# Constant products between TensorE's blocks, and the order of one expert's turn and one weight load in a gated MoE kernel

### Which function is being tuned?

```python
# x [4,256,256], context [4,256,128] (down), gate/up [4,256,256], w1 [8,256,1024], w2 [8,1024,256]
h = smooth_quant_linear(layernorm(x), guw)       # int8-like rounding by column and row maxima
gate, up = split(h, 2)
x = x + tanh(g_xattn) * smooth_quant_linear(silu(gate) * up, dw)
logits = layernorm(x) @ w_gate;  gates = softmax(logits);  idx1 = argmax(gates)
# place in the expert's queue by cumsum of the one-hot rows, kept if place < 128
h = gelu(dispatched @ w1[e]);  expert_out = h @ w2[e]
x = x + tanh(g_ffn) * combine(expert_out)
```

### Which lines change?

Four edits. (1) PE gets more of the constant products: one more behind `turn_w(0)`, one and two between the `turn2` blocks, one ahead of `product1(3)` and two behind it with a new helper that waits until DVE has read the bank (`fill_up`), six, six and five behind `turn4(0)`, `turn4(1)` and `turn4(2)`. (2) SP's `load_w1(3)` waits for the third gather (expert 3) instead of the first, and for `xgT_ready`, a wait that the following load had. (3) `slots_turn(2)` on PE moves from between the halves of `hidden(1, ...)` to behind `slot_gates`, and ACT's `turned(2)` behind `hidden_high(1, 1)`. (4) DVE's `expert_in(2)` moves from ahead of the five gate steps to behind `hidden_low(0, 1)`.

```diff
@@ sync
-            sp.wait_ge(rows_here[1], 16)
+            sp.wait_ge(rows_here[3], 16)
+            sp.wait_ge(xgT_ready, 1)
             load_w1(3)
-            sp.wait_ge(rows_here[2], 16)
-            sp.wait_ge(xgT_ready, 1)
             for e in range(4, E):
@@ scalar, loop over experts
-                if e + 1 < E:
+                if e + 1 < E and e != 1:
                     turned(e + 1)
                 hidden_high(e, 0)
                 gelu(e, 1)
                 hidden_high(e, 1)
+                if e == 1:
+                    turned(2)
@@ vector
             hidden_low(0, 0)
-            expert_in(2)
             link(nc.vector.tensor_reduce(zs[:], ex[:], AX, ALU.add))
...
             hidden_low(0, 1)
+            expert_in(2)
             split_low(1)
@@ tensor
+            def fill_up(b, n):
+
+
+                pe.wait_ge(gate_ready, b + 1)
+                pe.wait_ge(up_ready, b + 1)
+                fill(b, 0, n)
+
...
             turn_w(0)
-            fill(3, 0, 3)
+            fill(3, 0, 4)
             turn_x(0)
...
             turn2(0, 0)
+            fill(3, 0, 1)
             turn2(0, 1)
+            fill(3, 0, 2)
             turn2(1, 0)
...
             down_turn(3)
+            fill_up(1, 1)
             product1(3)
+            fill_up(2, 2)
             turn4(0)
+            fill(0, 1, 6)
             turn4(1)
+            fill(1, 1, 6)
             turn4(2)
+            fill(2, 1, 5)
             turn5(0)
...
                 hidden(e, 0)
-                if e + 1 < E:
+                if 1 < e < E - 1:
                     slots_turn(e + 1)
                 hidden(e, 1)
                 if e == 1:
                     slot_gates()
+                    slots_turn(2)
                 expert_out(e - 1)
```

### What does the profiler show before the change?

One profiled execution on the slowest core, in us unless ns is written; L12 is line 12 of the kernel. 1 busy time (PEld: TensorE's weight loads), 2 busy tenths in 40 slices (PEclk: granted clock), 3 DMA queues, 4 the chain that ended last, 5 costly groups with the idle time before them and its releaser, 6 DMA issues.

```text
span 118.2 us, 2177 instructions
## 1 busy us (share of the span) xinstructions
PE 99.9 (85%) x724; PEld 86.7 (73%) x724; DVE 82.7 (70%) x233; ACT 73.3 (62%) x159; POOL 57.3 (48%) x112
## 2 busy tenths in 40 slices
PE   1998698989447997989894999999999999999920
PEld 0384488788236986776693989899999989899810
DVE  1779995986963357996873999677785949577330
ACT  5065889989797445793964249577584849486000
POOL 6337898679767754393876601513050504022031
PEclk9999999999975559999999999999999999999996
DMA  2949999999291003220177899996999010101011
GB/s 108 304 85 349 387 346 375 310 399 300 76 317 37 0 22 148 96 89 0 47 238 299 263 374 411 357 389 253 404 332 331 0 37 0 44 0 50 0 44 44
DMA packets 14090, 22.66 MB, mean 192 GB/s; under 512 B 1287, under 2 KB 11527, under 8 KB 13056
## 3 DMA queue, kind: packets, MB, share of 16 engines
q1 hardware_dynamic: 13312, 20.46, 49.7%
q0 software_dynamic: 768, 2.07, 5.0%
HBM read 20.46 MB, written 2.10 MB: 191 GB/s over the span
## 4 chain that ended last, share of the span: by engine, by line
PE 54%; DVE 22%; DMA 9%; issue 6%; POOL 4%; POOLq 1%; SPq 1%; ACT 1%; DVEq 0%
PE bk L1393 20%; PE bk L1406 13%; PE bk L1408 6%; DMA gr<-out,gidx 5%; DMA x<-in_x 4%; PE bk L1308 3%; DVE am L750 3%; DVE am L722 2%; DVE wide_a L768 2%; PE bk L1298 2%; PE bk L1334 2%; DVE x L822 2%; PE bk L1379 1%; PE bk L1296 1%; DVE amd L775 1%
## 5 line engine op out<-in xcount | busy, mean ns | idle before, releaser
L483 POOL DMA_INDIRECT out<-xrow,sidx x8 | 11.3, 1412 | 37.2 <-DVE xrow L1149 31.0
L1393 PE MATMUL bk<-rows_w,w_sb 128*128 128x128 f32 x192 | 23.2, 275 | 0.3 <-DVE rows_w L973 0.3
L1406 PE MATMUL bk<-w2p,hh 128*128 128x512 f32 x64 | 23.3, 404 | 0.0
L1393 PEld LDWEIGHTS bk<-rows_w,w_sb 128*128 128x128 f32 x192 | 22.3, 192 | 0.9 <-DVE rows_w L973 0.7
L1408 PE MATMUL bk<-w2p,hl 128*128 128x256 f32 x64 | 17.9, 279 | 0.0
L576 ACT ACTIVATE w2p<-w_sb 128x1024 fp32r<-128x1024 f32 x12 | 12.0, 1046 | 6.3 <-PE bk L1408 6.3
L1137 DVE TENSOR_TENSOR hl<-bk,hh 128x512 fp32r<-128x512 f32 x16 | 11.0, 688 | 5.7 <-ACT hh L643 5.7
L1129 DVE TENSOR_TENSOR w2p<-w_sb,w2p 128x1024 fp32r<-128x1024 f32 x12 | 14.1, 1219 | 0.3
L1406 PEld LDWEIGHTS bk<-w2p,hh 128*128 128x128 f32 x64 | 12.0, 188 | 2.5
L636 ACT ACTIVATE bk<-bk 128x512 f32<-128x512 f32 x16 | 9.3, 581 | 6.1 <-PE bk L1393 6.1
L1408 PEld LDWEIGHTS bk<-w2p,hl 128*128 128x128 f32 x64 | 12.1, 189 | 0.0
(11 more groups left out here) (175 smaller groups left out, 228.8 us busy)
## 6 DMA issues: line engine op xcount, KB each, us to landing
w_sb<-in_w SPq DMA_DIRECT2D x12, 1024.0 KB, 6.1
x<-in_x SPq DMA_DIRECT2D x4, 256.0 KB, 3.7
cw<-in_ctx_gu SPq DMA_DIRECT2D x4, 256.0 KB, 5.5
cw<-in_w SPq DMA_DIRECT2D x1, 1024.0 KB, 5.6
out<-x SPq DMA_DIRECT2D x4, 256.0 KB, 2.0
x<-in_w SPq DMA_DIRECT2D x1, 1024.0 KB
wide_a<-in_w SPq DMA_DIRECT2D x1, 1024.0 KB, 5.0
wide_b<-in_w SPq DMA_DIRECT2D x1, 1024.0 KB, 8.2
```

The lines of the kernel that those rows point to most:

```text
L483: nc.gpsimd.indirect_dma_start(out_rows, bass.IndirectOffsetOnAxis(ap=sidx[:, e:e + 1], axis=0), yo[:, e % 2, :], None, bounds_check=B * T ...
L1393: ins = nc.tensor.matmul(HB[e % 2][:, m, (n % 4) * C:(n % 4 + 1) * C], wv[:, k, n * P:(n + 1) * P], xgT[:, e % B, k], start=(k == 0), stop ...
L1406: nc.tensor.matmul(YB[e % 2], hh[:, e % 2, n], w2p[:, e % 2, n].rearrange("p a d -> p (a d)"), start=(n == 0), stop=False)
```

### What were the times without the change?

| | |
|---|---|
| runs of before, median | 120.97 us (119.57 to 121.91, 3 runs) |
| profiled execution | 119.95 us, its span 118.2 us |
| mean granted TensorE clock | 0.948 |
| PE busy | 99.9 us (85%), 724 instructions |
| DVE / ACT / POOL busy | 82.7 / 73.3 / 57.3 us |
| DMA | 22.66 MB, mean 192 GB/s |
| chain that ended last | PE 54%, DVE 22%, DMA 9%, issue 6% |

### What did the forecast say?

It took PE at half clock behind `turn5(0)`, and lateness in the expert loop, as the bound: 119.95 - 3.8 (clock) - 1.7 (expert's turn) = 114.5 us, range 113.2 to 117.8 us.

### What happened to the run time?

| | before | changed |
|---|---|---|
| median, 4 executions each | 120.27 us (118.92 to 121.91) | 115.47 us (114.84 to 115.98) |
| profiled execution | 119.95 us, span 118.2 | 115.76 us, span 114.0 |
| mean granted clock in it | 0.948 | 0.995 |

A forecast was written before the change was run, and what follows sets the result against it.

The forecast's parts named there:

- What bounds the kernel: PE at half clock for 7.88 us from 36.48; in the expert loop, what is late at 64.85 us stays late.
- signs of being wrong: A 5 in the clock strip behind 28 us, `turn5(0)` past 36.8 us, or PE waiting at `hidden(3, 0)`.
- The fills around `turn4`: All 17 products behind the three `turn4` fit into PE's waits, 0.2 to 0.4 us to spare at full clock; cost 0.
- What they bring: Full clock from `turn5(0)` to `add_x(1)`: 4.0 us worked out, 3.8 taken for handovers; bounds 5.1 us and nothing.
- POOL's rounding: `round2(3)`, needed by `turn5(3)`, starts at 40.4 us and takes 1.1, leaving 0.4 us of room before PE needs it.
- The expert's turn: PE goes straight on before the third turn, so `expert_out(0)` starts earlier: 1.7 us gained, even with no faster gather.
- The weights: `load_w1(3)` goes out 3.9 to 7.1 us later, there by 71.7 at worst; `hidden(3, 0)` needs it at 75.6; cost 0.
- The sum: Whole kernel: 119.95 - 3.8 - 1.7 = 114.5 us, a span of 112.7.
- Rival A: Clock falls again near 40 us, among transposes behind the fills: 2.6 to 3.8 us lost, 117.1 to 118.3; chance 0.13.
- Rival B: Fills behind `turn4` do not hold the clock; it falls at 34.12 us as before: 119.4 us; chance 0.09.
- Rival C: The fills themselves run at half clock, already low when `turn4(0)` starts: 122.2 us, slower; chance 0.03.
- Rival D: A late third gather or weight load makes `hidden(3, 0)` wait, giving back the turn's gain: 116.2 us; chance 0.05.

The follow-up runs named there:

- third profile: The unmodified changed kernel, run and profiled again beside the kernel without the old products around `slots_turn(0)`: median 116.18 us.
- the larger dose: The changed kernel with 9, 9 and 8 products behind the three `turn4` instead of 6, 6 and 5: 115.56 us.
- the turn alone: The kernel before with the moved third turn, moved `expert_in(2)` and later weight load, without any new product: 117.62 us, ratio 0.993.
- the second profile: The unmodified changed kernel, run and profiled again beside the kernel without early products: median 115.55 us, profiled span 112.7 us.
- the leaner set: The changed kernel without the four early products, with 3, 3 and 2 behind the `turn4` and three more around `slots_turn(0)`: 115.67 us.
- bare_late: The changed kernel without the four old products around `slots_turn(0)` (three ahead, one behind): 116.58 us.

### Why was the prediction right, and what it missed?

**What bounds the kernel** was read rightly: half-speed PE behind `turn5(0)`, and the expert part after which nothing is made up. Both gains came where they were put. Two of the prediction's own signs of being wrong showed all the same: `turn5(0)` at 36.99 in the profiled execution, past 36.8, which was a late start and not the products (5.95 us behind `turn4(0)`), and a 5 in the strip behind 28 us, in the third profile.

**The fills around `turn4`** were costed at 0 and cost 0: 5.95 us from `turn4(0)` to `turn5(0)` before and after. The 0.2 us of cover for the second block was real too, since it starts with no wait left and is not late. The room was sized rightly as well: 0.20, 0.41 and 0.30 us, 0.91 together; the larger dose put 9 more products of 0.215 us, 1.94 us, into it, and 1.03 came out behind.

**What they bring** was 3.63 us for 3.8. The sum gave 4.0, and 0.2 was taken off for handovers; they took 0.36. From `turn5(0)` to `add_x(1)` are 4.80 us (36.99 to 41.79), where the sum had 4.4. PE needs 1.96 us up to the first batch of L1316, and 1.84 were worked out; DVE starts 1.15 us behind the start of the second batch, and 0.98 were worked out. The run with the larger dose shows what these are. There PE comes late enough to find everything ready and needs 1.83 us up to the first batch, and DVE, which waits 0.53 us for that batch, also starts 1.15 us behind its start (39.36 to 40.51). So in the changed kernel `add_x(1)` still starts as soon as PE's batch allows.

POOL's rounding, named as what is late next, was later than worked out. `round2(3)` on POOL was forecast 0.4 us ahead of PE. But it ends at 42.54, and PE's weight load for `turn5(3)` waits 0.29 us for it, in eleven of the twelve profiles with the products and not in that of the larger dose. It cost nothing that can be seen: from `add_x(1)` to `gidx` are 9.68 us with this wait and 9.67 before.

**The expert's turn**: 1.7 forecast, 1.75 measured, 1.85 with the turn alone, and nothing where the clock falls in `hidden(0)`. The second gather needed no speed of its own, as worked out.

**The weights**: the load was issued at 59.46 (forecast 59 to 62), released the next after 4.8 us, and PE waited for no weights.

**The sum** was right as a sum, and optimistic as a median. 119.95 - 3.63 - 1.75 = 114.6, and an execution in which nothing else moves gives that: the second profile, 114.43 us. The profiled one had +0.51 at the front and +0.64 at the first gather, which makes 115.7 of 115.76. Over the 13 executions of the changed kernel in the three groups the median is 115.9. The step that was short is the one that let the start and the stretch from `gidx` to the second turn stand as they were. It left the first gather as quick as in the profile of before, where it was used 3.8 us behind its issue (55.75 to 59.51) without a wait, and in the changed kernel it took up to 4.4. And the sum gave nothing for a second fall of the clock. What made the slowest execution of the changed kernel 118.57 us, at a mean clock of 0.974, is open: it was not profiled.

**Rival A** was right that the clock falls again, and wrong about the place. It put the fall near 40 us, among the transposes behind the fills, at 2.6 to 3.8 us. There it never came, in twelve profiles, so the rule of the Trainium skill ("TensorE: Matmul & The Clock Gate", Part 4: PE-mode transpose) is not borne out at this place, where batches of L1316 stand among the transposes. The profile of the leaner set is the plainer test: the clock came back to full at 17.0 us, and from 12.94 us on PE had run nothing but transposes, 3.72 of 4.06 us busy. What speaks for the rule is the stretch of the earlier trace rows: 7.88 us of work at half clock, 28 of its 35 instructions transposes or products of 9 columns. The fall came near 53 us, behind a stretch with many products of 8 to 32 columns, lasted 3.4 us and cost 1.6, in four of the twelve. **Rival B** did not happen once in twelve profiles. **Rival C** did not either; its mechanism was tried only as a price, at full clock. **Rival D** did not happen.

### What carries over to other kernels?

A gap of PE can cost twice: once as it stands, and once in a half-speed stretch behind it. Look in the strip for a low clock where PE is busy, and for the gaps ahead of it; constant products into banks that nobody reads cost nothing here as long as each group was shorter than the wait that it stood in, and half of what fits was enough. Cut the span at marks that every profile has before you compare two kernels: here it separated a steady gain of 3.6 us, and one of 1.75 to 1.85 us that holds while the clock does, from 1.6 us that came and went. And where one loss is taken away, ask what it had hidden: with the clock down in `hidden(0)`, neither the late gather nor the gain of the moved turn was to be seen.

### What did the runs show of the hardware?

The clock can fall while PE's row reads busy. In `bare_late` it fell at 54.2 us, 0.8 us into `hidden(0)`, and was back at 57.4. In the third profile of the changed kernel it fell at 53.2 us and stayed at half for 3.4 us although `hidden(0)` kept PE busy all the time. Ahead of it lay 4.7 us (48.48 to 53.21) with 24 instructions on PE, 14 of them products of 8 to 32 columns, and 0.47 and 0.30 us of waiting. The same stretch was followed by no fall in eight other profiles, so it is not shown to be the cause.

Before, it stayed at half for 10.2 us (34.12 to 44.36), 9.0 of them with PE busy, the 7.88 of the earlier trace rows among them. Transposes alone were enough to bring it back in the leaner set (13.6 to 17.0 us at half). A first gather of 128 rows, with no weight load issued beside it, was used 4.3 to 4.5 us behind its issue in three profiles, with DVE waiting for it, and 4.05 in a fourth (0.19 us of waiting); in the other ten it was there within 3.8 to 4.0 us.
